# Reordering VectorE's coupling work and the first steps of the gated layer in a fused transformer block

## What was changed

Three things are moved. First, in the coupling stage `minus_s` is done by batch (four tiles) after each of the first slots instead of by pair (eight tiles) in slots 2 to 5; the x1 parts of batches 6 and 7 (transposition, high part, low part) move from slots 2 and 4 to slots 8 and 9, the last one through another bank; and GpSimd's `scale_x1` of these two batches moves behind its first scalars of the third cycle. Second, the coupled outputs of batches 0 and 1 are made wholly on VectorE (`o3_early`) after the coupling of slot 9, so ScalarE's `scale_xn` starts with batch 2. Third, the gate and up products of chunk 2 go to the banks that the coupling net's layer 2 used, so chunk 2 waits for no earlier chunk and chunk 4 for chunk 0 only; ScalarE's first `silu_gate` goes ahead of the last tanh.

```diff
+EARLY = 2
+X1_SLOTS = {0: 5, 8: 6, 9: 7}
...
+        ps_x1T = [bank[0][:], bank67[:, 2:4].rearrange("p a n -> p (a n)")]
...
+        def gate_of(n):
+            return bank[1] if n == 2 else ps_gate[n % 2]
+
+        def up_of(n):
+            return bank[2] if n == 2 else ps_up[n % 2]
...
-            for b in (BATCHES - 2, BATCHES - 1):
-                scale_x1(b)
             for j in range(PAIRS):
                 scalars_2(j)
             for j in range(PAIRS):
                 scalars_3(j)
+                if j < 2:
+                    scale_x1(BATCHES - 2 + j)
...
-                if s in (0, 2, 4):
-                    hi_x1(BATCHES - 3 + s // 2)
+                if s in X1_SLOTS:
+                    hi_x1(X1_SLOTS[s])
...
             gelu_3(SLOTS - 1)
+            silu_gate(0)
             tanh_z(SLOTS - 1)
             for b in range(BATCHES + 1):
                 if b < BATCHES:
-                    silu_gate(CHUNKS * b)
-                    if b == 0:
-                        scale_xn(0)
+                    if b >= 1:
+                        silu_gate(CHUNKS * b)
                     silu_gate(CHUNKS * b + 1)
-                    if b + 1 < BATCHES:
-                        scale_xn(b + 1)
+                    if b + EARLY < BATCHES:
+                        scale_xn(b + EARLY)
                     silu_gate(CHUNKS * b + 2)
                 if b == 0:
-                    silu_o(0)
+                    for early in range(EARLY):
+                        silu_o(early)
...
+            def o3_early(b):
+
+                dve.wait_ge(ab_ready, 1)
+                dve.wait_ge(tx_ready, b + 1)
+                for t in range(TILES):
+                    i = TILES * (b % 2) + t
+                    last = dve.tensor_scalar(xn_tok[:, b, t], xn_tok[:, b, t], ab[:, b // 2, 2, i:i + 1], None, ALU.mult)
+                last.then_inc(xa_ready, 1)
+                dve.wait_ge(xa_ready, b + 1)
+                for t in range(TILES):
+                    i = TILES * (b % 2) + t
+                    last = dve.scalar_tensor_tensor(out=xn_tok[:, b, t], in0=tx_tok[:, b, t],
+                                                    scalar=ab[:, b // 2, 3, i:i + 1], in1=xn_tok[:, b, t],
+                                                    op0=ALU.mult, op1=ALU.add)
+                last.then_inc(o_ready, 1)
...
                 coupling(s)
                 if s < 2 * PAIRS:
                     next_r(s)
-                if 2 <= s < PAIRS + 2:
-                    minus_s(s - 2)
-                if s in (1, 3):
-                    lo_x1(BATCHES - 2 + s // 2)
+                if s < BATCHES - 1:
+                    minus_s(s)
+                if s == BATCHES - 2:
+                    minus_s(BATCHES - 1)
+                if s in (BATCHES - 1, BATCHES):
+                    lo_x1(s - 1)
+                if s == SLOTS - 3:
+                    for b in range(EARLY):
+                        o3_early(b)
...
-                if n >= 2 and 0 in parts:
-                    pe.wait_ge(sg_ready, n - 1)
+                free = {2: 0, 4: 1}.get(n, n - 1)
+                if free > 0 and 0 in parts:
+                    pe.wait_ge(sg_ready, free)
...
             gate_up(1)
             pe.wait_ge(h2_ready, 2 * SLOTS)
+            gate_up(2)
             pe.wait_ge(down_loaded, 16)
```

More of the change, by code:

```diff
@@ L146, in gated_block @@
         bank67 = ctx.enter_context(nc.psum_tensor("bank67", [P, TILES, SEQ // 2], F32))
-        ps_xT, ps_x1T, ps_q, ps_k, ps_kv, ps_num = bank[0], bank[0], bank[2], [bank[3], bank[4], bank[1]], bank[5], bank67
+        ps_xT, ps_q, ps_k, ps_kv, ps_num = bank[0], bank[2], [bank[3], bank[4], bank[1]], bank[5], bank67
+        ps_x1T = [bank[0][:], bank67[:, 2:4].rearrange("p a n -> p (a n)")]
         ps_h1, ps_h2 = [bank[3], bank[4]], [bank[1], bank[2]]
@@ L182, in gated_block @@
         h3_ps, h3_ready, z_ps, tt_ready = sem("h3_ps"), sem("h3_ready"), sem("z_ps"), sem("tt_ready")
-        r_ready, s_ready, cpl_ready, ab_ready, ax_ready, o_ready = [
-            sem(n) for n in ("r_ready", "s_ready", "cpl_ready", "ab_ready", "ax_ready", "o_ready")]
+        r_ready, s_ready, cpl_ready, ab_ready, xa_ready, ax_ready, o_ready = [
+            sem(n) for n in ("r_ready", "s_ready", "cpl_ready", "ab_ready", "xa_ready", "ax_ready", "o_ready")]
         gate_ps, up_ps, sg_ready, hid_ready = sem("gate_ps"), sem("up_ps"), sem("sg_ready"), sem("hid_ready")
@@ L374, in hi_x1 @@
                 act.wait_ge(x1T_ps, b + 1)
-                act.copy(x1_hi[:, b], ps_x1T[:]).then_inc(x1_hi_ready, 1)
+                act.copy(x1_hi[:, b], ps_x1T[b // 7]).then_inc(x1_hi_ready, 1)
             def global_act(i):
@@ L419, in scale_xn @@
                 act.wait_ge(ab_ready, b // 2 + 1)
-                if b == 0:
+                if b == EARLY:
                     act.wait_ge(tt_ready, SLOTS)
@@ L440, in silu_gate @@
                 m = CHUNK_ROWS[c]
-                act.activation(sg[n % 2][0:m], ps_gate[n % 2][0:m], ACT.Silu,
+                act.activation(sg[n % 2][0:m], gate_of(n)[0:m], ACT.Silu,
                                bias=bffn[0:m, c:c + 1]).then_inc(sg_ready, 1)
@@ L495, in _ @@
                 if b < BATCHES:
-                    silu_gate(CHUNKS * b)
-                    if b == 0:
-                        scale_xn(0)
+                    if b >= 1:
+                        silu_gate(CHUNKS * b)
                     silu_gate(CHUNKS * b + 1)
-                    if b + 1 < BATCHES:
-                        scale_xn(b + 1)
+                    if b + EARLY < BATCHES:
+                        scale_xn(b + EARLY)
                     silu_gate(CHUNKS * b + 2)
                 if b == 0:
-                    silu_o(0)
+                    for early in range(EARLY):
+                        silu_o(early)
                 if b >= 2:
                     norm_2(b - 2)
-                if b + 1 < BATCHES:
-                    silu_o(b + 1)
+                if b + EARLY < BATCHES:
+                    silu_o(b + EARLY)
         @block.vector
@@ L616, in lo_x1 @@
                 dve.wait_ge(x1_hi_ready, b + 1)
-                dve.tensor_tensor(x1_lo[:, b], ps_x1T[:], x1_hi[:, b].bitcast(F32), ALU.subtract).then_inc(x1_lo_ready, 1)
+                dve.tensor_tensor(x1_lo[:, b], ps_x1T[b // 7], x1_hi[:, b].bitcast(F32), ALU.subtract).then_inc(x1_lo_ready, 1)
             def coupling(s):
@@ L632, in next_r @@
                 dve.wait_ge(cpl_ready, s + 1)
-                if cycle == 1:
-                    dve.wait_ge(s_ready, j + 1)
                 for i in range(2 * TILES):
+                    if cycle == 1 and i % TILES == 0:
+                        dve.wait_ge(s_ready, 2 * j + i // TILES + 1)
                     n = 2 * TILES * j + i
@@ L645, in next_r, with minus_s @@
                         ins.then_inc(r_ready, 1)
[L647 to L653, removed]
+            def minus_s(b):
+                j, par = divmod(b, 2)
+                dve.wait_ge(r_ready, b + 1)
+                for t in range(TILES):
+                    n = TILES * b + t
+                    last = dve.scalar_tensor_tensor(out=pq[:, n, 1], in0=pq[:, n, 0], scalar=cpl[:, j, par, t:t + 1],
                                                     in1=pq[:, n, 1], op0=ALU.mult, op1=ALU.subtract)
                 last.then_inc(s_ready, 1)
+            def o3_early(b):
[6 more added lines that the diff above has]
+                dve.wait_ge(xa_ready, b + 1)
+                for t in range(TILES):
+                    i = TILES * (b % 2) + t
[3 more added lines that the diff above has]
+                last.then_inc(o_ready, 1)
             def o3(b):
                 j = b // 2
-                dve.wait_ge(ax_ready, b + 1)
+                dve.wait_ge(ax_ready, b - EARLY + 1)
                 for t in range(TILES):
@@ L675, in hidden @@
                     dve.wait_ge(down_ps, b - 1)
-                dve.scalar_tensor_tensor(out=hid[b % 2][0:m, c], in0=ps_up[n % 2][0:m],
+                dve.scalar_tensor_tensor(out=hid[b % 2][0:m, c], in0=up_of(n)[0:m],
                                          scalar=bffn[0:m, CHUNKS + c:CHUNKS + c + 1], in1=sg[n % 2][0:m],
@@ L856, in _ @@
                     finish(b - 3)
-                if b == 0:
-                    o3(0)
                 hidden(CHUNKS * b + 1)
-                if b + 1 < BATCHES:
-                    o3(b + 1)
+                if b + EARLY < BATCHES:
+                    o3(b + EARLY)
                 hidden(CHUNKS * b + 2)
@@ L944, in transpose_x1 @@
                 pe.wait_ge(x1n_ready, b + 1)
-                if b >= 1:
+                if 1 <= b < BATCHES - 1:
                     pe.wait_ge(x1_lo_ready, b)
                 pe.wait_ge(xT_lo_ready, min(b + 5, BATCHES))
-                transposes(ps_x1T, x1n[:, b % 2]).then_inc(x1T_ps, 1)
+                transposes(ps_x1T[b // 7], x1n[:, b % 2]).then_inc(x1T_ps, 1)
             def layer_1(s, pars=(0, 1)):
@@ L1021, in gate_up @@
```

(29 more changed lines are left out.)

## What the kernel has to compute

```python
xn = layernorm(x)
s = attn_ref(xn)            # linear attention, x1 = layer_norm(xn + attn), then
                            # ffn = silu(x1@Wg + bg) * (x1@Wu + bu) @ Wd + bd; layer_norm(x1 + ffn)
out = xn
for _ in range(3):          # three cycles of the coupling net
    tf = coupling_net(out)  # 128 -> 128 -> 64 -> 32 -> 1, gelu between, sigmoid at the end
    coupling = 0.1 + adaptive_range * (0.7 * gf + 0.3 * tf - 0.5) * 2.0
    out = out + coupling * twist(out)
result = x + s * silu(out)
```

## Where the time went without the edit

| | |
|---|---|
| median of 3 runs | 187.37 us (184.87 to 188.18) |
| profiled execution, its own time | 185.62 us |
| span of the profiled execution | 183.8 us |
| TensorE busy | 161.3 us (88%) |
| VectorE busy | 146.4 us (80%) |
| ScalarE busy | 124.9 us (68%) |
| GpSimd busy | 107.9 us (59%) |

### Profiler output for the unedited kernel

The page is one execution under the profiler, slowest core; times in us unless marked ns, Lnnn a source line. Parts: engine busy times, 40 slices in busy tenths (PEclk is TensorE's granted clock), DMA queues, the critical chain, the costliest instruction groups (busy, mean ns, idle before and its releaser), DMA issues.

```text
span 183.8 us, 3473 instructions
## 1 busy us (share of the span) xinstructions
PE 161.3 (88%) x979; PEld 114.0 (62%) x982; DVE 146.4 (80%) x567; ACT 124.9 (68%) x320; POOL 107.9 (59%) x204
## 2 busy tenths in 40 slices
PE   0289999999999989989969899789999999999920
PEld 0146777777777776446524445448887887888820
DVE  4694789999987988599999940366969889889695
ACT  2227866988979976978856685885576765774430
POOL 0259667879994689950011223139768586595981
PEclk9999999999999999999997999999999999999996
DMA  5980000000000000000000000000001010010113
GB/s 98 312 338 0 0 0 5 0 2 2 0 4 0 2 5 0 0 4 0 0 0 0 2 4 0 2 0 4 2 0 57 0 61 32 27 57 4 59 57 114
DMA packets 3331, 5.75 MB, mean 31 GB/s; under 512 B 496, under 2 KB 1136, under 8 KB 3312
## 3 DMA queue, kind: packets, MB, share of 16 engines
q1 hardware_dynamic: 3312, 5.52, 9.0%
HBM read 3.43 MB, written 2.10 MB: 30 GB/s over the span
## 4 chain that ended last, share of the span: by engine, by line
PE 54%; DVE 21%; POOL 8%; ACT 7%; issue 4%; DMA 3%; SPq 1%; DVEq 0%; ACTq 0%; POOLq 0%
PE bank L1041 11%; DVE r_tok L639 6%; PE bank L1029 6%; PE bank L1030 5%; PE bank L1031 5%; DVE pq L652 5%; PE bank L885 5%; DVE r_tok L642 3%; DMA r_tok<-in_w_first 3%; POOL rstd L231 3%; PE bank L969 3%; PE bank L918 2%; PE bank L919 2%; PE bank L921 2%; PE bank L930 2%
## 5 line engine op out<-in xcount | busy, mean ns | idle before, releaser
L441 ACT ACTIVATE pq<-bank,bffn 128x512 f32<-128x512 f32 (+1 forms) x24 | 16.3, 685 | 16.4 <-PE bank L1031 16.4
L231 POOL TENSOR_TENSOR rstd<-ve,minus_half 128x4 f32<-128x4 f32 (+1 forms) x25 | 24.8, 992 | 2.1
L1041 PE MATMUL bank<-wd,pq 128*128 128x128 f32 x168 | 23.4, 283 | 0.0
L230 POOL TENSOR_SCALAR ve<-mv 128x4 f32<-128x4 f32 (+1 forms) x25 | 5.1, 206 | 30.1 <-DVE nm L539 29.2
L1029 PE MATMUL bank<-x_hi,ffn_hi 128*128 128x512 f32 (+1 forms) x48 | 20.8, 433 | 1.8 <-ACT pq L441 1.3
L676 DVE SCALAR_TENSOR_TENSOR pq<-bank,bffn,pq 128x512 f32<-128x512 f32 (+1 forms) x24 | 17.8, 746 | 5.0 <-ACT pq L441 3.2
L1041 PEld LDWEIGHTS bank<-wd,pq 128*128 128x128 f32 x168 | 21.2, 193 | 0.2
L392 ACT ACTIVATE q_stage<-bank,col 128x512 f32<-128x512 f32 x24 | 16.3, 686 | 6.8 <-PE bank L885 6.0
L1030 PE MATMUL bank<-x_lo,ffn_hi 128*128 128x512 f32 (+1 forms) x48 | 19.0, 396 | 0.0
L1031 PE MATMUL bank<-x_hi,ffn_lo 128*128 128x512 f32 (+1 forms) x48 | 19.0, 395 | 0.0
L921 PE MATMUL bank<-first_hi,xT_lo 128*128 128x512 f32 x32 | 15.4, 482 | 0.0
(11 more groups left out here) (134 smaller groups left out, 463.6 us busy)
## 6 DMA issues: line engine op xcount, KB each, us to landing
x_tok<-in_x SPq DMA_DIRECT2D x8, 256.0 KB, 6.3
out<-pq SPq DMA_DIRECT2D x7, 256.0 KB, 2.0
r_tok<-in_w_ffn SPq DMA_DIRECT2D x1, 341.0 KB, 6.2
r_tok<-in_w_first SPq DMA_DIRECT2D x1, 320.0 KB, 5.3
out<-pq SPq DMA_DIRECT2D x2, 128.0 KB, 1.8
small<-in_w_small SPq DMA_DIRECT2D x1, 242.0 KB, 4.0
row<-in_rows SPq DMA_DIRECT2D x1, 192.0 KB, 5.8
wd<-in_w_down SPq DMA_DIRECT2D x1, 192.0 KB, 6.3
```

Source lines behind the costliest of these rows:

```text
L231: return pool.tensor_tensor(rstd[i][:, b, ts], ve[i][:, b, ts], minus_half[:, ts], ALU.pow)
L1041: last = pe.matmul(dst[:, t * P:(t + 1) * P], hid[b % 2][0:m, c, t * P:(t + 1) * P], wd[0:m, c], start=False, stop=(c == CHUNKS - 1))
```

## On the chip

The edit saved 3.6% of the run time.

The changed kernel took 179.68 us (median of 4, 179.24 to 180.51) against 187.27 us, a ratio of 0.964 with a 95% interval of 0.954 to 0.974: 3.6% faster. When it was run once more beside other kernels the ratio was 0.966 (0.961 to 0.970).

What follows compares the result with a forecast made beforehand. VectorE's chain of r was taken to bound the coupling stage, ScalarE and two banks the gated layer's start, TensorE the rest. Gains of 2.9 and 2.9 us, 5.8 of about 187, gave 181.4 us, range 178.5 to 185.5.

Steps and rivals of the forecast that it cites:

- two gains of 2.9 us each: Coupling stage and start of the gated layer: 2.9 us less in each, 5.8 us of about 187 in sum.
- The forecast for the coupling stage: Coupling stage: a shorter chain of r on VectorE saves 2.9 us, with two moved transpositions still on TensorE.
- the last r end about 2 us earlier and the r before it about 4 us: End of VectorE's chain in the coupling stage: last r about 2 us earlier, the r before it about 4.
- 1.5 us of this excess: First r, 4.50 us against the last's 2.19: moving GpSimd's scaling away saves 1.5 us, as the normalisation stays.
- stays in sum and only gets even: Coupling stage: minus_s's 2.18 us blocks stay in sum but in halves, making a slot's work nearly even at 3.5 us.
- The start of the gated layer: Chunk 5 starts some 2.9 us earlier relative to the coupling's end, with table load and first silu ahead of last tanh.
- The step that TensorE is full behind it: After the start of the gated layer TensorE is full, so what is won before it should reach the end.
- The way to a slower kernel: If silu's table lacks tanh, two more 1.28 us loads on ScalarE; with exposed x1 work and delaying early outputs, near 190 us.
- The early outputs: VectorE has room for them while the last slots run; in the slower case they delay the first hidden product.
- the x1 work of slots 8 and 9: Coupling stage, part of the slower case near 190 us: the x1 work moved to these slots is fully exposed.

## Looking back

### Why the prediction was right

The forecast was 181.4 us from two gains of 2.9 us each; the kernel took 179.68 us. Both gains were there, one of them half as large again.

**The main cause, the coupling stage.** VectorE's chain of r (the coupling net's next input, which VectorE makes after each slot) set the pace of the coupling stage, and the change made that chain shorter and more even: on TensorE the nine slots from the layer-2 product of slot 1 to that of slot 10 took 30.32 us instead of 34.72 us. With this half of the change alone the kernel took 182.93 us against 187.19 us, 4.3 us of the 7.6 us.

**The term that was mis-sized.** The forecast for the coupling stage was 2.9 us; it measured 4.40 us. The forecast had the last r end about 2 us earlier and the r before it about 4 us; counted from the start of the first r they came 3.56 and 5.65 us earlier. One reason is the first r, whose eight tiles took 4.50 us beside GpSimd's normalisation and scaling and now take 2.19 us. The forecast took 1.5 us of this excess as saved, because the normalisation stays; all 2.31 us went. The normalisation costs an r next to nothing (with the bias matmuls moved, an r beside it took 2.31 us, an undisturbed one 2.19 us), and nearly all of the excess was the scaling: with the scaling alone put back the first r took 4.35 us and the nine slots 2.23 us more. The other 1.2 us of the 3.56 us are the two low parts of x1, 0.60 us each, that left the chain. The forecast gives no sum for its 2 us and its 2.9 us; its own 1.5 us and these two parts already make 2.7 us for the last r.

**Order counted as well as sum.** The forecast said that minus_s (an update of VectorE's tensors for later r) stays in sum and only gets even, and that the r before the last gains most. That is right, and it is why TensorE's nine slots got 4.40 us shorter and not only the 3.56 us of the chain. In the kernel before, VectorE's work was so uneven that TensorE last waited for the next-to-last r, 0.80 us until 103.99 us; behind it TensorE needed another whole slot of its own, 3.21 us, to the slot-10 product, and the last r was there in time. In the changed kernel the last wait is for the last r, so this 3.21 us is gone, and the r that is waited for starts 24.94 us behind the first instead of 26.13 us, which is the other 1.19 us.

Put back alone, the other parts cost time as well. With minus_s in whole pairs again VectorE waited 0.76 us twice for a tanh in the first slots, the last r came 2.0 us later, and the kernel took 183.2 us. With the x1 parts in their old slots the last r came 1.5 us later, the nine slots grew by 1.75 us, and the kernel took 182.0 us. The three together are more than 4.40 us, so they aren't additive. One reason shows in the trace before: there VectorE has no such waits, as the slow first r fills that time. None of the parts was added alone to the kernel before.

**The start of the gated layer.** Forecast 2.9 us, measured 3.10 us, from the slot-10 product to the first product of chunk 5 (the last chunk of the second batch): 13.39 us instead of 16.49 us. With this half alone the kernel took 184.06 us, 3.1 us less than before. About half of it is that ScalarE's multiplications and VectorE's additions no longer take turns ahead of the third hidden product: with the outputs of the first two batches made as before, this stretch took 1.62 us more. The table load ahead of the last tanh was worth 0.60 us and the freed banks 0.46 us. These are stretches of single profiled executions; in the kernel's time none of the three, undone alone, stood clear of the noise (181.1, 180.3 and 179.3 us against 180.3 us).

**What was won stayed.** The step that TensorE is full behind it held: from chunk 5 to the end it took 58.4 us before and 58.3 us after.

**The way to a slower kernel** that I named, two more table loads because of a tanh after a silu, did not happen: the tanh ran between two silus without a load. The early outputs weren't in the way either; the last of them ended at 112.93 us, before the first silu did at 113.22 us. And the x1 work of slots 8 and 9, feared to be fully exposed, made the way from the slot-8 to the slot-9 product 3.60 us instead of 3.21 us.

**What the forecast didn't see.** In the profiled execution of the changed kernel TensorE's granted clock fell from 1.00 to 0.56 at 68 us, ahead of the first coupling, and the entry into the stage took 1.65 us more (10.24 against 8.59 us), so the spans differ by 6.5 us and not by the 7.5 us of the two stretches (7.5 less 1.65, and 0.63 us from an earlier start of the stage). The change doesn't touch this place, and the fall came in nine of the eleven profiles with this order of work, though not in that of the kernel before.

### What to carry to other kernels

Where one engine's chain runs through several slots, write down for each slot what it must do before the next product waits on it, and move what isn't needed yet into the gaps of the early slots or behind the last link; here that, with a slowed first link freed, was worth 4.4 us though no instruction was saved (3473 in both). When two engines slow each other, look which instruction of the other is running: leaving a normalisation beside a chain cost 0.1 us and a multiplication of two tensors 2.2 us. And where TensorE waits and its next work is tiny, put a larger piece there: with the bias matmuls a little later, or with the last numerator ahead of the wait, the kernel took 178.3 us, less than both kernels compared here, though the intervals of their ratios (0.950 to 0.962 and 0.951 to 0.964) still touch the changed kernel's.

### What the runs showed of the hardware

- A VectorE instruction of 347 ns on two tensors stretched to 1378 ns while GpSimd multiplied two tensors, and hardly at all while GpSimd normalised one; there GpSimd paid, with 2.26 us instead of 1.73 us for four instructions.
- Tanh ran after a silu with no table load, and after a gelu too, so both tables hold it. The Trainium skill, "ScalarE: Activation LUTs", section "What ACT_TABLE_LOAD costs", gives 1283 ns for a load, which the trace shows (1.28 us), and 1380 ns more for a drain, which it doesn't: the last gelu ended at 111.21 us and the silu began at 112.53 us, 1.32 us later.
- TensorE's clock fell to 1.2 GHz after waits of 0.67 to 1.75 us, not each time: the same order of work kept the clock in two profiles of eleven, and a wait of 0.94 us in one kernel brought no fall. How far the wait and how far the small matmuls behind it count was not separated.
